# Attention with a modulated layer on one core: x transposed by the host's layout, and AV between the halves of K's projection

## The chip, the core and the metric

The kernel runs on one core of one Trainium2 chip (TensorE, VectorE = DVE, ScalarE = ACT, GpSimd = POOL, and SyncE = SP, which issues the transfers here). The metric is device time in microseconds (us): the median of the runs shown, smaller is better.

## The reference

For 128 batches of 128 tokens by 512 features, in float32: attention with 16 heads of 32 over the tokens and one image key (129 keys), causal, a residual, then a layer that mixes the tokens' reshaped rows with a weight modulated by the condition.

```python
qkv = x @ c_attn_w + c_attn_b                    # q, k, v: 512 columns each
k, v = concat([img @ uk_w.T + uk_b, k]), concat([img @ uv_w.T + uv_b, v])
attn = softmax(mask(q @ k.T / sqrt(32)))         # per head
x = x + (attn @ v) @ c_proj_w + c_proj_b
w = weight / sqrt(512) * y                       # per batch, then normalized by rows
x = x + einsum('boi,bil->bol', w, x.reshape(b, 512, 128)).reshape(b, 128, 512)
```

## The kernel before, in words

Two batches make a pair, and 64 pairs are worked through, with the program of each engine written out by hand: `step(p, back, ahead)` of every engine handles pair p, finishes pair p−1 (`back`: its AV, output projection and modulated layer), and prepares pair p+1 (`ahead`: its x, K and Q). The engines meet at semaphores only. Each float32 operand of a large matmul is split into a high part (`_hi`, kept by ACT) and the rest (`_lo`, kept by DVE), and three products are added (`three_products`, L677 to L679).

TensorE's step (L842): the four score groups of pair p, with V's projection in four parts of six matmuls between them (L751, L721); the transposes of x of pair p+1 (`transpose_x`, L671) behind the fourth score group, ahead of V's last part, into the PSUM tile A; AV of pair p−1 for its two batches (`attend`, L764); K of pair p+1 into A (`project_k`); the output projection of pair p−1 into B (`project_out`); Q of pair p+1 into B, whose second half waits for the second batch's first residual; then `modulated` of pair p−1 into A, which waits for `yx_lo` and for `k_lo`.

ACT's step (L442): four score evictions (L449), `keep_xT_hi` of pair p+1 (L363) from A, 32 exponentials (L389, each with an accumulator read) with the two `keep_aT_hi` (L476) of pair p−1 after the first 8 and the first 12, then `keep_k_hi` (four chunks L379 and the image column L382), two `keep_yx_hi` (L396), `keep_q_hi` (L371).

DVE's step (L624): the row maxima (L531) in four groups, with `keep_xT_lo` (L490) ahead of the fourth; `keep_v` (L524); two `keep_aT_lo` (L577); `invert_sum` of batch 0 (`rz`, L542); first residual 0 (L556); `invert_sum` 1; `transpose_blocks` 0 (L549); first residual 1; `keep_k_lo` (four chunks L501 and the image column L504); two `keep_yx_lo` (L490); `transpose_blocks` 1; `keep_q_lo` (L514); `demodulate` (L569).

POOL's step (L337): four causal selects (L342); `normalize` of batch 0 in four chunks (L322); `add_bias` (L334: x plus the projection's bias); `scale_y` of pair p−1, batch 0 (L311); two chunks of batch 1; `scale_y` batch 1; the other two chunks. A block transpose waits for all four chunks of its batch.

SP's queue (L273): store of pair p−2; the mask; `vrow` after `v_kept`; the load of x of pair p+2 once `add_bias` of pair p has read its slot; then for each batch `place_p` (four transfers of `pB` to DRAM) and `take_p` (one back into `pT`), which AV reads one step later.

Of the kernel before, what the change touches and what calls it, by code (L numbers as in the profile page):

```python
# [10 lines left out]
P = 128  # L11
NB = 128
PAIRS = NB // 2
# [39 lines left out]

def build(nc, x, cond, mask, wqkv, bqkv, wproj, bproj, uk_w, uk_b, uv_w, uv_b, l1w, out):
    x_v = x.rearrange("b s e -> s b e")
# [5 lines left out]
    with ExitStack() as ctx:  # L61
# [25 lines left out]
        vrow = sb("vrow", [P, 2, E])  # L87
        xin = sb("xin", [P, 2, 2, E])
        xb = sb("xb", [P, 2, 2, E])
# [45 lines left out]
        w_sq = flat_pB[1].rearrange("p (c d s) -> p c d s", c=NC, d=NC)  # L135
        uT = [v[:, 0, 0, :], v[:, 0, 1, :], xin[:, 1, 0, :], xin[:, 1, 1, :]]
        cond_nat, condT = cond_st[:, 0], cond_st[:, 1].rearrange("p (c b) -> p c b", c=NC)
# [17 lines left out]

        x_loaded = [sem(f"x_loaded{n}") for n in range(2)]
        mask_loaded = [sem(f"mask_loaded{n}") for n in range(2)]
        stored = [sem(f"stored{n}") for n in range(2)]
        vrow_loaded = sem("vrow_loaded")
        xt_done = sem("xt_done")  # L160
        xhi_done = sem("xhi_done")
# [46 lines left out]
        def _(sp):  # L208
            def load_x(p):
                sp.dma_start(xin[:, p.slot], x_v[:, bass.ds(p.batch(), 2), :]).then_inc(x_loaded[p.slot], 16)  # L210

# [9 lines left out]
            sp.dma_start(cond_nat, cond).then_inc(cond_loaded, 16)  # L221
            load_x(Pair(0))
            sp.dma_start(uk_nat, uk_w.rearrange("(o p) i -> p o i", p=P)).then_inc(uk_loaded, 16)
# [23 lines left out]
            sp.dma_start(vrow_dram, vrow_st).then_inc(vrow_stored, 16)  # L247
            sp.wait_ge(unit_done, VROW + 1)
            load_x(Pair(1))
            sp.wait_ge(vrow_stored, 16)  # L250
# [22 lines left out]
            def step(p, back, ahead):  # L273
                if p.k > 1:
                    store(p.at(-2))
                if ahead:
                    if back:
                        sp.wait_ge(max_done, p.at(-1).count(2, 2))
                    load_mask(p.at(1))
                    sp.wait_ge(v_kept, p.count(2, 2))  # L280
                    load_vrow(p.at(1))
                if p.k + 2 < PAIRS:
                    sp.wait_ge(xb_done, p.count(1, 1))
                    load_x(p.at(2))
                for b in range(2):
                    place_p(p, b)
                    take_p(p, b)

# [8 lines left out]
        def _(pool):  # L297
# [27 lines left out]
            def add_bias(p):  # L325

                pool.wait_ge(x_loaded[p.slot], p.dma())
                if p.k == 0:
                    pool.wait_ge(bias_loaded, 16 * 7)
                    pool.wait_ge(w_hi_done, NC + 1)  # L330
                    pool.wait_ge(w_lo_done, NC + 1)
                if p.k > 1:
                    pool.wait_ge(stored[p.slot], p.at(-2).dma())
                nc.gpsimd.tensor_tensor(xb[:, p.slot], xin[:, p.slot],  # L334
                                        pbias[:].unsqueeze(1).to_broadcast([P, 2, E]), ALU.add).then_inc(xb_done, 1)

            def step(p, back, ahead):  # L337
                for b in range(2):
                    for g in range(2):
                        pool.wait_ge(s_kept, p.count(4, 2 * b + g + 1))  # L340
                        s = S[b][:, 8 * g:8 * g + 8, 0:P]
                        nc.gpsimd.affine_select(out=s, in_=s, compare_op=ALU.is_ge, fill=mask_out, base=0,  # L342
                                                pattern=[[0, 8], [-1, P]], channel_multiplier=1)\
                            .then_inc(sel_done, 1)
                normalize(p, 0, range(NC))
                add_bias(p)
                if back:
                    scale_y(p.at(-1), 0)
                normalize(p, 1, range(0, 2))
                if back:  # L350
                    scale_y(p.at(-1), 1)
                normalize(p, 1, range(2, NC))

# [6 lines left out]
        def _(act):  # L360
            def keep_xT_hi(p):
                act.wait_ge(xt_done, p.count(2, 2))
                nc.scalar.activation(xT_hi[:, p.slot].rearrange("p e b t -> p b e t"),  # L363
                                     A[:].rearrange("p b (e t) -> p b e t", e=NC), ACT.Copy).then_inc(xhi_done, 1)

# [75 lines left out]

            def step(p, back, ahead):  # L442
                for n in range(4):
                    act.wait_ge(s_done, p.count(4, n + 1))
                    if back and n % 2 == 0:
                        act.wait_ge(blocks_done, p.at(-1).count(2, n // 2 + 1))
                    heads = slice(8 * (n % 2), 8 * (n % 2) + 8)
                    scores = att[:, :, 0:2 * KPAD].rearrange("p j (c k) -> p j c k", c=2)
                    nc.scalar.activation(S[n // 2][:, heads, :].rearrange("p (c j) k -> p j c k", c=2),  # L449
                                         scores[:, :, :, 0:KEYS], ACT.Copy, scale=QSCALE).then_inc(s_kept, 1)  # L450
                if ahead:
                    keep_xT_hi(p.at(1))
                exps(p, 0, range(0, 8))
# [5 lines left out]
                exps(p, 0, range(12, H))  # L459
                exps(p, 1, range(H))  # L460
                if ahead:
                    keep_k_hi(p.at(1))
                if back:
                    keep_yx_hi(p.at(-1), 0)
                    keep_yx_hi(p.at(-1), 1)
# [22 lines left out]
        def _(dve):  # L488
# [3 lines left out]
            def keep_xT_lo(p):  # L492
                dve.wait_ge(xhi_done, p.count(1, 1))
                splits_low(xT_lo[:, p.slot].rearrange("p e b t -> p b e t"), A[:].rearrange("p b (e t) -> p b e t", e=NC),
                           xT_hi[:, p.slot].rearrange("p e b t -> p b e t")).then_inc(xlo_done, 1)

# [126 lines left out]

            def step(p, back, ahead):  # L624
                row_max(p, 0, 0)
                row_max(p, 0, 1)
                row_max(p, 1, 0)
                if ahead:
                    keep_xT_lo(p.at(1))
                row_max(p, 1, 1)  # L630
# [8 lines left out]
                if back:  # L639
                    first_residual(p.at(-1), 0)  # L640
                invert_sum(p, 1)
                transpose_blocks(p, 0)
                if back:
# [25 lines left out]
        def _(pe):  # L669
# [11 lines left out]

            def transpose_x(p, back):
                pe.wait_ge(x_loaded[p.slot], p.dma())
                if back:
                    pe.wait_ge(klo_done, p.at(-1).count(1, 1))
                if p.k > 2:
                    pe.wait_ge(out_done, p.at(-3).count(2, 2))
                for b in range(2):
                    for c in range(NC):
                        last = transpose(A[:, b, P * c:P * c + P], xin[:, p.slot, b, P * c:P * c + P])  # L690
                    last.then_inc(xt_done, 1)

            def x_moving(p, n):
                return tuple(t[:, p.slot, n].rearrange("p b t -> p (b t)") for t in (xT_hi, xT_lo))

            def project_k(p):
                pe.wait_ge(xlo_done, p.count(1, 1))
                for c in range(NC):
                    w = slice(E + P * c, E + P * c + P)
                    last = three_products(columns(A, c), [((w_hi[:, n, w], w_lo[:, n, w]), x_moving(p, n))  # L700
                                                          for n in range(NC)])
                last.then_inc(k_done, 1)

# [22 lines left out]

            def scores_and_v(p, back, ahead):

# [12 lines left out]
                for n in range(4):  # L741
# [11 lines left out]
                    last.then_inc(s_done, 1)  # L753
                    if n == 3 and ahead:
                        transpose_x(p.at(1), back)
                    for _ in range(6):
# [46 lines left out]
            transposes(Y, [by_chunk[:, c, :] for c in range(NC)])  # L803
            transpose_x(Pair(0), 0)
            pe.wait_ge(uk_loaded, 16)
# [6 lines left out]
            pe.wait_ge(w_lo_done, NC)  # L812
            project_k(Pair(0))
            pe.wait_ge(uv_loaded, 16 * NC)
# [27 lines left out]
            def step(p, back, ahead):  # L842
                scores_and_v(p, back, ahead)
                if not back:
                    demod_sums(p)
                pe.wait_ge(s_kept, p.count(4, 4))
                if back:
                    for b in range(2):
                        attend(p.at(-1), b)
                if ahead:  # L850
                    project_k(p.at(1))
                if p.k == 1:
# [44 lines left out]
```

## Time and profile before

| | |
|---|---|
| median of 3 runs | 2548.8 us (2548.78 to 2554.53) |
| profiled execution | 2549.75 us |
| its span, first to last instruction | 2548.0 us |
| busy share of the span | TensorE 91%, weight loads 80%, DVE 74%, ACT 61%, POOL 42% |
| chain that ended last, by engine | ACT 41%, TensorE 36%, DVE 19% |
| DMA moved | 390 MB, 49.1% of 16 engines' span |

The profile is one execution taken by the hardware profiler. The span starts at 0 us; a row of the timeline gives start, duration, engine, line, operation, the tile written and the tiles read, and in brackets the idle time of the engine just before with what released it. Matmuls are pipelined, so their rows overlap; the distance from start to start is what one costs. Spans on POOL are rough.

### The profile page before, as it was taken

Reading aid. Unit: us, or ns where it says so; the run is one execution under the profiler, and the core shown is the slowest. Engines: PE = TensorE matmul, PEld = TensorE weight load, DVE = VectorE, ACT = ScalarE, POOL = GpSimd, SP = SyncE. Lnnn points to the kernel's source line nnn. Section 1 sums busy time; section 2 is a strip of 40 time slices with the busy share of each in tenths; the row PEclk is TensorE's granted clock in tenths of the full one; section 3 lists DMA queues with packets and bytes.
Section 4 is the critical chain, followed back from the end, with each engine's and each line's share of the span. In section 5 each row is a group of like instructions: output and inputs, shape, how many; then the busy total and the mean of one; then the engine's idle time right before and its main releaser. Section 6 shows DMA issues by size and latency. Waiting matters only on the chain.

```text
span 2548.0 us, 61813 instructions
## 1 busy us (share of the span) xinstructions
PE 2330.5 (91%) x23200; PEld 2049.3 (80%) x23200; DVE 1874.2 (74%) x6545; ACT 1555.6 (61%) x5668; POOL 1079.3 (42%) x969
## 2 busy tenths in 40 slices
PE   6799999999999999999999999999999999999995
PEld 6688888878888888888888888888888888888885
DVE  3677777787777777787777777777777777777774
ACT  4656756756756656656656656656656656657653
POOL 0334434444444444444444444344344344344342
PEclk8899999999999999999999999999999999999997
DMA  4355455454454454454454454454554554554553
GB/s 166 100 172 156 135 176 152 138 178 150 139 179 146 144 178 144 146 179 138 151 178 137 153 170 141 157 165 143 160 168 139 161 169 136 162 158 147 162 154 97
DMA packets 159516, 390.16 MB, mean 153 GB/s; under 512 B 16752, under 2 KB 33136, under 8 KB 142832
## 3 DMA queue, kind: packets, MB, share of 16 engines
q1 hardware_dynamic: 159216, 386.21, 49.1%
q8 instruction: 183, 3.00, 0.5%
q14 instruction: 117, 0.96, 0.1%
HBM read 218.11 MB, written 168.03 MB: 152 GB/s over the span
## 4 chain that ended last, share of the span: by engine, by line
ACT 41%; PE 36%; DVE 19%; issue 2%; DMA 1%; POOL 1%; SPq 0%; POOLq 0%; DVEq 0%; ACTq 0%
ACT S L389 31%; PE B L721 12%; PE att L751 8%; DVE pB L549 6%; PE A L677 5%; DVE yx_lo L490 5%; ACT aT_hi L476 5%; PE A L678 5%; PE A L679 5%; DVE k_lo L501 4%; ACT S L449 3%; ACT xT_hi L363 2%; DVE k_lo L504 2%; DVE xb L556 1%; POOL S L322 0%
## 5 line engine op out<-in xcount | busy, mean ns | idle before, releaser
L389 ACT ACTIVATE S<-S,nmax 128x129 f32<-128x129 f32 x2048 | 795.8, 413 | 1.0 <-DVE nmax L538 1.0
L322 POOL TENSOR_TENSOR S<-S,rz 128x512 f32<-128x512 f32 x512 | 520.3, 1043 | 537.5 <-DVE rz L542 537.5
L449 ACT ACTIVATE S<-att 128x1032 f32<-128x1032 f32 x256 | 266.1, 1039 | 748.5 <-PE att L751 748.5
L531 DVE CUSTOM_DVE_ANT_0 S<-S,maskb 128x129 f32<-128x129 f32 x2048 | 620.9, 368 | 138.0 <-POOL S L342 137.4
L342 POOL TENSOR_SCALAR_AFFINE_SELECT S<-S 128x1024 f32<-128x1024 f32 x256 | 284.1, 1110 | 892.7 <-ACT S L449 892.7
L389 ACT ACTIVATION_READ_ACCUMULATOR S<-S,nmax 128x1 f32 x2048 | 432.5, 211 | 0.0
L677 PE MATMUL A<-yx_hi,l_hi 128*128 128x256 f32 x1024 | 295.7, 289 | 111.8 <-DVE yx_lo L490 111.7
L677 PE MATMUL B<-xT_hi,w_hi 128*128 128x256 f32 x1024 | 295.6, 289 | 42.9 <-DVE xb L556 42.6
L677 PE MATMUL A<-xT_hi,w_hi 128*128 128x256 f32 x1024 | 295.9, 289 | 22.6 <-DVE w_lo L490 11.5
L677 PEld LDWEIGHTS A<-yx_hi,l_hi 128*128 128x128 f32 x1024 | 195.1, 191 | 123.6 <-issue 111.9
L549 DVE STREAM_TRANSPOSE pB<-S 128x2048 f32<-128x2048 f32 x128 | 291.4, 2277 | 1.1 <-POOL S L322 0.9
L678 PE MATMUL A<-yx_lo,l_hi 128*128 128x256 f32 x1024 | 290.5, 284 | 0.0
L679 PE MATMUL A<-yx_hi,l_lo 128*128 128x256 f32 x1024 | 290.1, 283 | 0.0
L679 PE MATMUL A<-xT_hi,w_lo 128*128 128x256 f32 x1024 | 289.0, 282 | 0.0
L678 PE MATMUL A<-xT_lo,w_hi 128*128 128x256 f32 x1024 | 288.8, 282 | 0.0
L678 PE MATMUL B<-xT_lo,w_hi 128*128 128x256 f32 x1024 | 288.6, 282 | 0.0
L679 PE MATMUL B<-xT_hi,w_lo 128*128 128x256 f32 x1024 | 287.9, 281 | 0.0
L677 PEld LDWEIGHTS B<-xT_hi,w_hi 128*128 128x128 f32 x1024 | 193.4, 189 | 57.8 <-DVE xb L556 55.2
L721 PE MATMUL B<-w_hi,xT_hi 128*128 128x512 f32 x512 | 228.2, 446 | 0.0
L677 PEld LDWEIGHTS A<-xT_hi,w_hi 128*128 128x128 f32 x1024 | 193.5, 189 | 39.1 <-DVE xT_lo L490 24.9
L556 DVE TENSOR_TENSOR xb<-B,xb 128x512 f32<-128x512 f32 x128 | 86.0, 672 | 179.1 <-PE B L679 179.1
L569 DVE SCALAR_TENSOR_TENSOR xb<-A,dnorm,xb 128x128 f32<-128x128 f32 x512 | 143.2, 340 | 93.6 <-PE A L679 93.6
(102 smaller groups left out, 5706.7 us busy)
## 6 DMA issues: line engine op xcount, KB each, us to landing
p_blocks<-pB SPq DMA_DIRECT2D x512, 256.0 KB, 4.8
pT<-p_blocks SPq DMA_DIRECT2D x128, 1024.0 KB, 5.9
xin<-in_x SPq DMA_DIRECT2D x64, 512.0 KB, 3.6
vrow<-v_rows SPq DMA_DIRECT2D x64, 512.0 KB, 3.6
out<-xb SPq DMA_DIRECT2D x64, 512.0 KB, 6.8
maskb<-in_mask_Bx1x1xS_ff SPq DMA_DIRECT2D x64, 128.0 KB, 6.8
S<-in_L_cond_c_attn_w SPq DMA_DIRECT2D x2, 768.0 KB, 8.5
pB<-in_L_cond_uk_w SPq DMA_DIRECT2D x1, 1024.0 KB, 7.5
```

Source lines behind the costliest of these rows:

```text
L322: nc.gpsimd.tensor_tensor(s, s, rz[:, b, heads].unsqueeze(2).to_broadcast([P, HC, P]), ALU.mult).then_inc(norm_done, 1)
L342: nc.gpsimd.affine_select(out=s, in_=s, compare_op=ALU.is_ge, fill=mask_out, base=0, pattern=[[0, 8], [-1, P]], channel_multiplier=1)\
L389: last = nc.scalar.activation(S[b][:, h, :], S[b][:, h, :], ACT.Exp, bias=nmax[:, b, h:h + 1], accum_out=zsum[:, b, h:h + 1])
L449: nc.scalar.activation(S[n // 2][:, heads, :].rearrange("p (c j) k -> p j c k", c=2), scores[:, :, :, 0:KEYS], ACT.Copy, scale=QSCALE).the ...
L531: last = nc.vector.tensor_tensor_reduce(out=S[b][:, h, :], in0=S[b][:, h, :], in1=maskb[:, p.slot, b, :], scale=1.0, scalar=LOWEST, op0=AL ...
L549: nc.vector.transpose(pB[b][:].rearrange("p j h q -> p h j q"), S[b][:, :, 0:P]).then_inc(blocks_done, 1)
L569: last = nc.vector.scalar_tensor_tensor(out=x1, in0=columns(unit, d)[:, P * b:P * b + P], scalar=dnorm[:, q.batch() + b, d:d + 1], in1=x1, ...
L677: nc.tensor.matmul(out_ap, l_h, r_h, start=(i == 0), stop=False)
L678: nc.tensor.matmul(out_ap, l_h, r_l, start=False, stop=False)
L679: last = nc.tensor.matmul(out_ap, l_l, r_h, start=False, stop=(i == n - 1))
L721: last = nc.tensor.matmul(B[:, b, :], left, right, start=(n == m == 0), stop=(n == NC - 1 and m == 2))
L751: last = nc.tensor.matmul(att[:, j, to], q[rows, c, b, :], k[rows, c, b, :], start=(m == 0), stop=(m == 2))
```

## The change

The host also hands over x transposed (`in_xt`: one row of 1024 numbers per pair and partition), so x has two inputs: `xin`, in x's own layout, with one buffer in place of two, for the bias addition; and `xT`, one buffer, read by `keep_xT_hi` and `keep_xT_lo`. TensorE transposes no x. `project_k` is split into two halves: the first stands behind the scores and V, the second behind AV. `keep_xT_hi` and `keep_xT_lo` stand first in their engines' steps. On ACT the first `keep_yx_hi` stands ahead of `keep_k_hi`. On DVE `transpose_blocks` 0 stands ahead of the second `invert_sum`. On POOL `scale_y` 0 follows the first batch's chunks, `scale_y` 1 follows one chunk of the second batch, and `add_bias` is last. On SP the transposed x of pair p+2 is loaded after `xlo_done` of pair p+1, and x of pair p+1 between `place_p` and `take_p` of batch 1, after `xb_done`.

```diff
             def load_x(p):
-                sp.dma_start(xin[:, p.slot], x_v[:, bass.ds(p.batch(), 2), :]).then_inc(x_loaded[p.slot], 16)
+                sp.dma_start(xin[:], x_v[:, bass.ds(p.batch(), 2), :]).then_inc(x_loaded, 16)
+            def load_xt(p):
+                sp.dma_start(xT[:].rearrange("p c b t -> p (c b t)"), xt[p.k]).then_inc(xt_loaded, 16)
...
                 if p.k + 2 < PAIRS:
+                    sp.wait_ge(xlo_done, p.at(1).count(1, 1))
+                    load_xt(p.at(2))
+                place_p(p, 0)
+                take_p(p, 0)
+                place_p(p, 1)
+                if ahead:
                     sp.wait_ge(xb_done, p.count(1, 1))
-                    load_x(p.at(2))
-                for b in range(2):
-                    place_p(p, b)
-                    take_p(p, b)
+                    load_x(p.at(1))
+                take_p(p, 1)
...
                 normalize(p, 0, range(NC))
+                if back:
+                    scale_y(p.at(-1), 0)
+                normalize(p, 1, range(0, 1))
+                if back:
+                    scale_y(p.at(-1), 1)
+                normalize(p, 1, range(1, NC))
                 add_bias(p)
-                if back:
-                    scale_y(p.at(-1), 0)
-                normalize(p, 1, range(0, 2))
-                if back:
-                    scale_y(p.at(-1), 1)
-                normalize(p, 1, range(2, NC))
...
             def keep_xT_hi(p):
-                act.wait_ge(xt_done, p.count(2, 2))
-                nc.scalar.activation(xT_hi[:, p.slot].rearrange("p e b t -> p b e t"),
-                                     A[:].rearrange("p b (e t) -> p b e t", e=NC), ACT.Copy).then_inc(xhi_done, 1)
+                act.wait_ge(xt_loaded, p.count(16, 16))
+                if p.k > 1:
+                    act.wait_ge(v_done, p.at(-2).count(2, 2))
+                nc.scalar.activation(xT_hi[:, p.slot], xT[:], ACT.Copy).then_inc(xhi_done, 1)
...
             def step(p, back, ahead):
+                if ahead:
+                    keep_xT_hi(p.at(1))
                 for n in range(4):
...
-                if ahead:
-                    keep_xT_hi(p.at(1))
                 exps(p, 0, range(0, 8))
...
                 exps(p, 1, range(H))
+                if back:
+                    keep_yx_hi(p.at(-1), 0)
                 if ahead:
                     keep_k_hi(p.at(1))
                 if back:
-                    keep_yx_hi(p.at(-1), 0)
                     keep_yx_hi(p.at(-1), 1)
...
             def step(p, back, ahead):
+                if ahead:
+                    keep_xT_lo(p.at(1))
                 row_max(p, 0, 0)
                 row_max(p, 0, 1)
                 row_max(p, 1, 0)
-                if ahead:
-                    keep_xT_lo(p.at(1))
...
+                transpose_blocks(p, 0)
                 invert_sum(p, 1)
-                transpose_blocks(p, 0)
...
-            def project_k(p):
+            def project_k(p, half):
                 pe.wait_ge(xlo_done, p.count(1, 1))
+                if p.k > 0:
+                    pe.wait_ge(klo_done, p.at(-1).count(1, 1))
+                if p.k > 2:
+                    pe.wait_ge(out_done, p.at(-3).count(2, 2))
-                for c in range(NC):
+                for c in range(2 * half, 2 * half + 2):
...
-                    if n == 3 and ahead:
-                        transpose_x(p.at(1), back)
...
             def step(p, back, ahead):
-                scores_and_v(p, back, ahead)
+                scores_and_v(p, back)
                 if not back:
                     demod_sums(p)
+                if ahead:
+                    project_k(p.at(1), 0)
                 pe.wait_ge(s_kept, p.count(4, 4))
                 if back:
                     for b in range(2):
                         attend(p.at(-1), b)
                 if ahead:
-                    project_k(p.at(1))
+                    project_k(p.at(1), 1)
```

## Rows read from the trace of the kernel before

**Rows 1.** The waits of TensorE (who waited for whom: us in total, times, longest).

```profile
PE att L764 <- DMA pT<-p_blocks: 10.3, 7, 6.5
```

**Rows 2.** The chain that ended last, one step (start us, us, what).

```profile
1029.01 1.00 ACT xT_hi L363
1030.00 3.08 ACT S L389 x16
```

**Rows 3.** The timeline of TensorE, one step.

```profile
1013.90 0.36 PE L677 MATMUL A<-yx_hi,l_hi 128*128 128x256 f32 x1 [1.67 <-DVE yx_lo L490]
...
1027.85 1.09 PE L671 MATMUL A<-ident,xin 128*128 128x128 f32 x8
1028.69 0.48 PE L721 MATMUL B<-w_hi,xT_hi 128*128 128x512 f32 x1
...
1030.26 1.95 PE L764 MATMUL att<-pT,v 128*32 128x128 f32 x64
1032.37 0.39 PE L677 MATMUL A<-xT_hi,w_hi 128*128 128x256 f32 x1
...
1038.17 0.39 PE L677 MATMUL B<-wp_hi,aT_hi 128*128 128x512 f32 x1
...
1052.26 0.36 PE L677 MATMUL A<-yx_hi,l_hi 128*128 128x256 f32 x1 [1.67 <-DVE yx_lo L490]
```

**Rows 4.** The timeline of ACT, the same step.

```profile
1032.99 1.11 ACT L476 ACTIVATE aT_hi<-att,vimgT 128x128 fp32r<-128x128 f32 x4
...
1044.27 1.56 ACT L379 ACTIVATE k_hi<-A,kbias 128x256 fp32r<-128x256 f32 x4
1045.69 0.24 ACT L382 ACTIVATE k_hi<-kimgT 128x8 fp32r<-128x8 f32 x1
...
1049.00 0.63 ACT L396 ACTIVATE yx_hi<-yx 128x512 fp32r<-128x512 f32 x1 [2.36 <-POOL yx L311]
1049.53 0.82 ACT L371 ACTIVATE aT_hi<-B,qbias 128x256 fp32r<-128x256 f32 x2
```

**Rows 5.** The timeline of POOL, the same step.

```profile
1038.57 4.04 POOL L322 TENSOR_TENSOR S<-S,rz 128x512 f32<-128x512 f32 x4 [8.41 <-DVE rz L542]
1042.57 2.40 POOL L334 TENSOR_TENSOR xb<-xin,pbias 128x1024 f32<-128x1024 f32 x1
...
1048.92 2.04 POOL L322 TENSOR_TENSOR S<-S,rz 128x512 f32<-128x512 f32 x2
```

**Rows 6.** The timeline of DVE, the same step.

```profile
1023.05 0.30 DVE L531 CUSTOM_DVE_ANT_0 S<-S,maskb 128x129 f32<-128x129 f32 x1 [2.05 <-POOL S L342]
...
1031.10 1.21 DVE L490 TENSOR_TENSOR xT_lo<-A,xT_hi 128x1024 fp32r<-128x1024 f32 x1
...
1038.24 0.25 DVE L542 RECIPROCAL rz<-zsum 128x16 f32<-128x16 f32 x1 [0.42 <-ACT S L389]
...
1044.59 2.25 DVE L549 STREAM_TRANSPOSE pB<-S 128x2048 f32<-128x2048 f32 x1
...
1047.35 1.63 DVE L501 SCALAR_TENSOR_TENSOR k_lo<-A,kbias,k_hi 128x256 fp32r<-128x256 f32 x4
1048.90 1.10 DVE L504 TENSOR_TENSOR k_lo<-kimgT,k_hi 128x8 fp32r<-128x8 f32 x1
...
1049.91 1.60 DVE L490 TENSOR_TENSOR yx_lo<-yx,yx_hi 128x512 fp32r<-128x512 f32 x1
```

**Rows 7.** Timelines of DVE, POOL and TensorE in two other steps.

```profile
742.46 0.77 DVE L504 TENSOR_TENSOR k_lo<-kimgT,k_hi 128x8 fp32r<-128x8 f32 x1
...
1432.39 0.17 DVE L504 TENSOR_TENSOR k_lo<-kimgT,k_hi 128x8 fp32r<-128x8 f32 x1
...
1432.47 1.54 DVE L490 TENSOR_TENSOR yx_lo<-yx,yx_hi 128x512 fp32r<-128x512 f32 x1
...
1433.43 1.49 POOL L322 TENSOR_TENSOR S<-S,rz 128x512 f32<-128x512 f32 x1
...
1435.60 0.36 PE L677 MATMUL A<-yx_hi,l_hi 128*128 128x256 f32 x1 [1.51 <-DVE yx_lo L490]
```

More of the change, by code:

```diff
@@ L51, in batch, with build @@
         return 2 * self.k
-def build(nc, x, cond, mask, wqkv, bqkv, wproj, bproj, uk_w, uk_b, uv_w, uv_b, l1w, out):
+def build(nc, x, xt, cond, mask, wqkv, bqkv, wproj, bproj, uk_w, uk_b, uv_w, uv_b, l1w, out):
     x_v = x.rearrange("b s e -> s b e")
@@ L87, in build @@
         vrow = sb("vrow", [P, 2, E])
-        xin = sb("xin", [P, 2, 2, E])
+        xin = sb("xin", [P, 2, E])
+        xT = sb("xT", [P, NC, 2, P])
         xb = sb("xb", [P, 2, 2, E])
@@ L135, in build @@
         w_sq = flat_pB[1].rearrange("p (c d s) -> p c d s", c=NC, d=NC)
-        uT = [v[:, 0, 0, :], v[:, 0, 1, :], xin[:, 1, 0, :], xin[:, 1, 1, :]]
+        uT = [v[:, 0, 0, :], v[:, 0, 1, :], v[:, 1, 0, :], v[:, 1, 1, :]]
         cond_nat, condT = cond_st[:, 0], cond_st[:, 1].rearrange("p (c b) -> p c b", c=NC)
@@ L153, in build @@
         dn_step, dn_root = sem("dn_step"), sem("dn_root")
-        x_loaded = [sem(f"x_loaded{n}") for n in range(2)]
+        x_loaded, xt_loaded = sem("x_loaded"), sem("xt_loaded")
         mask_loaded = [sem(f"mask_loaded{n}") for n in range(2)]
@@ L159, in build @@
         vrow_loaded = sem("vrow_loaded")
-        xt_done = sem("xt_done")
         xhi_done = sem("xhi_done")
@@ L221, in _ @@
             sp.dma_start(cond_nat, cond).then_inc(cond_loaded, 16)
-            load_x(Pair(0))
+            load_xt(Pair(0))
             sp.dma_start(uk_nat, uk_w.rearrange("(o p) i -> p o i", p=P)).then_inc(uk_loaded, 16)
@@ L247, in _ @@
             sp.dma_start(vrow_dram, vrow_st).then_inc(vrow_stored, 16)
-            sp.wait_ge(unit_done, VROW + 1)
-            load_x(Pair(1))
+            load_x(Pair(0))
+            sp.wait_ge(xlo_done, 1)
+            load_xt(Pair(1))
             sp.wait_ge(vrow_stored, 16)
@@ L325, in add_bias @@
             def add_bias(p):
-                pool.wait_ge(x_loaded[p.slot], p.dma())
+                pool.wait_ge(x_loaded, p.count(16, 16))
                 if p.k == 0:
@@ L333, in add_bias @@
                     pool.wait_ge(stored[p.slot], p.at(-2).dma())
-                nc.gpsimd.tensor_tensor(xb[:, p.slot], xin[:, p.slot],
+                nc.gpsimd.tensor_tensor(xb[:, p.slot], xin[:],
                                         pbias[:].unsqueeze(1).to_broadcast([P, 2, E]), ALU.add).then_inc(xb_done, 1)
@@ L345, in step @@
                 normalize(p, 0, range(NC))
-                add_bias(p)
                 if back:
                     scale_y(p.at(-1), 0)
-                normalize(p, 1, range(0, 2))
+                normalize(p, 1, range(0, 1))
                 if back:
                     scale_y(p.at(-1), 1)
-                normalize(p, 1, range(2, NC))
+                normalize(p, 1, range(1, NC))
+                add_bias(p)
             run_pairs(step)
@@ L493, in keep_xT_lo @@
                 dve.wait_ge(xhi_done, p.count(1, 1))
-                splits_low(xT_lo[:, p.slot].rearrange("p e b t -> p b e t"), A[:].rearrange("p b (e t) -> p b e t", e=NC),
-                           xT_hi[:, p.slot].rearrange("p e b t -> p b e t")).then_inc(xlo_done, 1)
+                splits_low(xT_lo[:, p.slot], xT[:], xT_hi[:, p.slot]).then_inc(xlo_done, 1)
             def keep_k_lo(p):
@@ L680, in three_products, with x_moving @@
                 return last
-            def transpose_x(p, back):
-                pe.wait_ge(x_loaded[p.slot], p.dma())
-                if back:
+            def x_moving(p, n):
+                return tuple(t[:, p.slot, n].rearrange("p b t -> p (b t)") for t in (xT_hi, xT_lo))
+            def project_k(p, half):
+                pe.wait_ge(xlo_done, p.count(1, 1))
+                if p.k > 0:
                     pe.wait_ge(klo_done, p.at(-1).count(1, 1))
@@ L687, in transpose_x @@
                     pe.wait_ge(out_done, p.at(-3).count(2, 2))
-                for b in range(2):
-                    for c in range(NC):
[L690 to L694, printed above, removed]
-            def project_k(p):
-                pe.wait_ge(xlo_done, p.count(1, 1))
-                for c in range(NC):
+                for c in range(2 * half, 2 * half + 2):
                     w = slice(E + P * c, E + P * c + P)
@@ L701, in project_k @@
                                                           for n in range(NC)])
-                last.then_inc(k_done, 1)
+                if half:
+                    last.then_inc(k_done, 1)
             def project_q(p, back):
@@ L725, in project_v, with scores_and_v @@
                             yield
-            def scores_and_v(p, back, ahead):
+            def scores_and_v(p, back):
                 v_steps = project_v(p)
@@ L803, in _ @@
             transposes(Y, [by_chunk[:, c, :] for c in range(NC)])
-            transpose_x(Pair(0), 0)
             pe.wait_ge(uk_loaded, 16)
@@ L812, in _ @@
             pe.wait_ge(w_lo_done, NC)
-            project_k(Pair(0))
+            for half in range(2):
+                project_k(Pair(0), half)
             pe.wait_ge(uv_loaded, 16 * NC)
@@ L892 @@
         args.append(nc.dram_tensor(f"in_{name}", a.shape, _mybir.dt.from_np(a.dtype), kind="ExternalInput").ap())
+        if name == 'x':
+            t = a.reshape(PAIRS, 2, P, NC, P).transpose(0, 4, 3, 1, 2)
+            arrays["in_xt"] = _np.ascontiguousarray(t.reshape(PAIRS, P, NC * 2 * P))
+            args.append(nc.dram_tensor("in_xt", (PAIRS, P, NC * 2 * P), _mybir.dt.float32, kind="ExternalInput").ap())
     args.append(nc.dram_tensor("out_0", (NB, P, E), _mybir.dt.float32, kind="ExternalOutput").ap())
```

## The prediction

> **What bounds the kernel now.** I read the page first: TensorE is busy for nine tenths of the span, which by itself would say that removing TensorE work pays. The waits by engine come next; they say who is late. Then the chain of waits over one pair step, and last the timeline of each engine over the same step. The steps repeat: the first matmul of `modulated` starts at 1013.90 and the next one at 1052.26 [rows 3], so one step takes 38.36 us, and 62 of the 64 steps (all but the first and the last) have this form. I work out one step and multiply.
>
> The reader is to see a loop in those rows. `modulated`, the four score groups and V's first three parts run on TensorE without a gap to 1027.85. Then the chain goes over to ACT: the last score eviction, `xT_hi` for 1.00 us, then the exponentials [rows 2], with the two `aT_hi` copies between them. When the second half's exponentials are done, DVE runs the first block transpose, first residual, `k_lo` and the two `yx_lo` splits, and only then may `modulated` start: it stood idle for 1.67 us, released by `yx_lo` [rows 3]. So TensorE is waiting at the end of each step, and 0.84 us less matmul work does not come off by itself. What counts is when ACT starts its first `aT_hi` copy (1032.99) [rows 4], and how long it takes from there to `modulated`. The first `rz` follows at 1038.24 [rows 6]; I call that instant R. Before, `modulated` starts at R+14.02. The change acts on both parts.
>
> **First part: up to R.** The transposes go: V's last part starts at 1027.85 in place of 1028.69 [rows 3], 0.84 us earlier. It lasts 1.57 us (1028.69 to 1030.26), so it ends at 1029.42. There AV used to start. Now half of K's projection stands in front: the whole took 5.80 us (1032.37 to 1038.17), its half 2.90. AV starts at 1032.32 instead of 1030.26, 2.06 us later. AV for both batches takes 2.11 us, the first one 1.06, and with some 0.1 us for its last matmul to land (an estimate from rows of 0.3 us per matmul) the first `aT_hi` can start at 1033.48.
>
> On ACT `xT_hi` leaves the place behind the evictions, and the exponentials start about 1 us earlier (near 1029.0 in place of 1030.00). The eight in front of `aT_hi` take 3.08 us [rows 2] and end near 1032.1. ACT then waits 1.4 us for AV. Where it was the work of ACT that set the time of `aT_hi`, it is now TensorE's order. From 1032.99 to 1033.48 is **0.49 us later**: the ACT time that the host's layout freed is more than given back by the half projection ahead of AV. R moves by the same 0.49 us, since all from `aT_hi` to R stays on ACT in its order. K's second half and `project_out` follow AV without a wait: `project_out` comes at 1037.33 (1032.32 + 2.11 + 2.90), and its first operand needs ACT's four copies (1.11 us from 1033.48 [rows 4]) and DVE's four behind them, done before 1036; the second batch has a further half of `project_out` as cover.
>
> **What is moved at no cost.** `xT_hi` now stands ahead of the score evictions, where ACT idles for several us while `modulated` runs. `xT_lo` moves from the middle of the row maxima, where it took 1.21 us, to the front, where DVE idled 2.05 us for POOL's select [rows 6]. Its input is now in SBUF; it may then have to share with that select, as `yx_lo` does below, which I bound by 0.3 us, what is left of it when the select is due; if this cover went, the first exponential would be late by that much, and ACT waits 1.4 us later anyhow. On SP's queue the load of transposed x waits for `xlo_done` of the next pair, which has come long before `v_kept` ahead of it; the plain x load waits for the bias addition between the two `place_p`/`take_p` halves, which has ended by then. Each step loads 512 KB more. Only 7 AV matmuls waited for `pT`, 10.3 us in all [rows 1], and AV moves 2.06 us later, so I take nothing for transfers; a `pT` later by less than that is hidden.
>
> **Second part: from R to `modulated`.** POOL normalizes the first batch from R+0.33 to R+4.37 [rows 5]. Then it no longer runs the bias addition (2.40 us) but `scale_y` (its start R+4.33). DVE does the first block transpose as soon as POOL is done, R+4.40, instead of at R+6.35 behind the second `rz`. It takes 2.25 us [rows 6], so the second `rz` comes at R+6.65 (before: R+6.18). POOL follows 0.33 us later, as at R: chunk 0 of the second batch at R+6.98, `scale_y` R+7.98, chunk 1 R+8.98, chunk 2 R+9.98, chunk 3 R+10.98 (1.00 us each).
>
> On ACT the place of `k_hi` (1044.27, R+6.03) goes to the first `yx_hi`, 0.53 us from start to the next start [rows 4], so `k_hi` starts at R+6.56 and its image column ends 1.66 us later (1044.27 to 1045.93), at R+8.22. DVE can begin `k_lo` at R+8.25 (before: 1047.35, R+9.11), and 1.55 us later, R+9.80, comes the small `k_lo` image column [rows 6]. From here two engines meet. This column (8 elements) took 1.10 us at 1048.90: POOL's chunk had started at 1048.92 [rows 5], and DVE's instruction with both inputs in SBUF stood until it ended. `yx_lo` then stood behind the next chunk, 1.60 us at 1049.91 [rows 6]. This repeats in nearly every step.
>
> What happens when DVE is already waiting when a chunk ends is shown by two steps that fell differently [rows 7]. At 742.46 the column waited 0.6 us and went through at the boundary of two chunks. At 1432.39 it passed in 0.17 us; `yx_lo` then waited from 1432.47 for the current chunk, ran, and held back the next chunk (1433.43, 1.49 us long); the second `yx_lo` ran behind that one. So they take turns. After the change the column (R+9.80) is there 0.18 us before chunk 2 (R+9.98), thus waiting when chunk 1 ends, and I take it to go through. Then it is the step of 1432: chunk 2 runs, `yx_lo`, chunk 3, `yx_lo`. There `modulated` started at 1435.60, 2.17 us after the start of the held chunk. Here that chunk is chunk 3 at R+10.98, so `modulated` starts at R+13.15 in place of R+14.02: **0.87 us earlier**. Q's second half, which waits for the first residual behind the second `rz`, has 2.9 us of work like half of K and is through by R+11, so TensorE is free before that.
>
> **The sum.** 0.49 − 0.87 = −0.38 us a step, times 62 is −23.6 us. At the start I take nothing (the first x load only changes its layout). At the end the bias addition leaves POOL's queue ahead of the last pair's chunks, 2.40 us, of which the later `rz` takes some back: −1 us. The profiled execution took 2549.75 us, 0.95 above the median shown. 2549.75 − 24.6 gives **2525 us**. Bounds from the same rows: AV's first result may come 0.1 earlier or 0.2 later, which is 2519 to 2537; beside other small shifts I put this case at 2510 to 2540.
>
> **Rivals.** (a) *Slower: the bias addition comes between the two `yx_lo`.* If the column is 0.15 us later or POOL as much earlier than I put it, it meets chunk 2 as at 1048.90, where a lead of 0.02 us was not enough. It goes through at R+11.02, loses to chunk 3 once more, the first `yx_lo` ends 1.60 us after R+10.98, and POOL's next is the bias addition: it waits for `yx_lo` to about R+12.45 and then holds the second `yx_lo` for its 2.40 us, to R+14.85. From a chunk's end (1434.92) to `modulated` (1435.60) it was 0.68 us [rows 7], which gives R+15.53: 1.51 + 0.49 = 2.00 us a step, 2549.75 + 124 = 2674 us. For it speaks that the margin is 0.18 us on a sum of ten rows; against it, that both times come from R and the lead is nine times that of before. The Trainium skill, page "SBUF — State Buffer", section "Who interferes with whom", says that issue order decides who blocks, and that the winner holds the pair for the whole instruction. By that rule alone the column would have passed at 1048.90, where it started first by its row; the measurement differs, so at a lead of hundredths I go by the rows. Chance 0.14.
>
> (b) *Nothing is left.* AV or the ACT order is later by another 0.3 us, or the first block transpose by as much, and gain and loss cancel: 2541 to 2557 us. For it speaks that 0.38 is the difference of two terms that were each put together from several rows. Chance 0.12; a further 0.04 for a loss of the same kind up to 2570.
>
> (c) *`yx_lo` gets in right behind the column, ahead of chunk 2.* Then chunk 2 is the held one (R+9.98) and `modulated` comes at R+12.15: −1.87 + 0.49, −1.38 us a step, 2549.75 − 86 = 2464 us. Against it: behind the column at 742.46 and at 1048.90 POOL's chunk came first. Chance 0.05.
>
> **How the numbers follow.** The forecast has 0.65. A measurement of this kernel can tell some 0.3% (7.6 us) from no change. Faster: 0.65 + 0.05 = 0.70; same 0.12; slower 0.04 + 0.14 = 0.18. The range leaves out (a) and (c), 0.19 together, and takes in the forecast's bounds and (b): 2495 to 2570, reaching below 2510 for a transpose or a first `aT_hi` that comes a few tenths earlier than I put it.
>
> **What would show it.** Right: no transposes of x in the timeline; an ACT wait of about 1.4 us for AV ahead of the first `aT_hi`, which stands about 19.6 us after the first `modulated` matmul (before 19.09); the second `rz` 6.6 us behind the first; one chunk of some 1.5 us between two `yx_lo`; a step of 38.0 us; TensorE still waiting for `yx_lo`. Wrong: a `yx_lo` of about 2.9 us under the bias addition (then a), two `yx_lo` that end more than a microsecond earlier (then c), AV waiting for `pT`, or ACT not waiting for AV at all.

## The result and the profile after

| | before | changed |
|---|---|---|
| median | 2549.32 us (2548.78 to 2554.53, 4 runs) | 2459.73 us (2458.89 to 2466.57, 4 runs) |
| ratio to before | | 0.965, 95% interval 0.9628 to 0.9672 |
| span of the profiled execution | 2548.0 us | 2458.7 us |
| one step, median | 38.35 us | 36.98 us |
| first `modulated` matmul to the first `rz` (R) | 24.33 us | 24.78 us |
| R to the next `modulated` | 14.02 us | 12.20 us |

The change is 3.5% faster, 90 us where 25 were forecast, and below the range. The span is some 89 us shorter: 2.9 lie ahead of the first `modulated` (131.9 us before, 129.0 after; over the profiles of all runs this varies from 124.5 to 133.2), 83.2 in the 61 steps up to the third last `modulated`, 3.1 behind it. The last two lines of the table are the two parts of the forecast. The first part went as foreseen, 0.45 us lost where 0.49 were put down. The second part gained 1.82 us where 0.87 were put down. That single term is all but 0.04 us of the miss in a step: 1.37 us gained instead of 0.38.

First the waits of TensorE and of ACT in the changed kernel (us in total, times, longest).

```profile
PE A L686 <- DVE yx_lo L500: 110.0, 64, 5.4
PE B L686 <- DVE xb L565: 27.8, 60, 0.5
...
PE att L765 <- DMA pT<-p_blocks: 8.7, 4, 6.7
...
ACT aT_hi L486 <- PE att L765: 99.3, 63, 10.3
```

The last row was hardly there before (17.9 us, 2 times). ACT now waits for AV in every step. The `pT` row answers to [rows 1]: transfers did not become late, though 512 KB more are loaded in a step. And TensorE still waits for `yx_lo` ahead of every `modulated`, as long as before (there 111.7 us, 63 times): taking the transposes away left it as idle as it was.

The timelines of TensorE and ACT over one step of the changed kernel; they answer to [rows 3, 4].

```profile
979.53 0.36 PE L686 MATMUL A<-yx_hi,l_hi 128*128 128x256 f32 x1 [1.63 <-DVE yx_lo L500]
...
994.97 0.28 PE L686 MATMUL A<-xT_hi,w_hi 128*128 128x256 f32 x1
...
997.90 1.96 PE L765 MATMUL att<-pT,v 128*32 128x128 f32 x64
...
1016.51 0.36 PE L686 MATMUL A<-yx_hi,l_hi 128*128 128x256 f32 x1 [1.63 <-DVE yx_lo L500]
```

```profile
999.05 1.15 ACT L486 ACTIVATE aT_hi<-att,vimgT 128x128 fp32r<-128x128 f32 x4 [1.34 <-PE att L765]
...
1010.34 0.65 ACT L405 ACTIVATE yx_hi<-yx 128x512 fp32r<-128x512 f32 x1
1010.86 1.57 ACT L388 ACTIVATE k_hi<-A,kbias 128x256 fp32r<-128x256 f32 x4
1012.29 0.25 ACT L391 ACTIVATE k_hi<-kimgT 128x8 fp32r<-128x8 f32 x1
```

Half of K stands from 994.97 to 997.90, 2.93 us (2.90 forecast). ACT's first `aT_hi` comes 19.52 us after `modulated` (19.09 before) and waited 1.34 us for AV (1.4 forecast).

The timelines of DVE and POOL in the same step, from R (1004.31) on; they answer to [rows 5, 6].

```profile
1004.31 0.26 DVE L551 RECIPROCAL rz<-zsum 128x16 f32<-128x16 f32 x1 [0.40 <-ACT S L398]
...
1008.73 2.31 DVE L558 STREAM_TRANSPOSE pB<-S 128x2048 f32<-128x2048 f32 x1 [2.25 <-POOL S L330]
1010.96 0.21 DVE L551 RECIPROCAL rz<-zsum 128x16 f32<-128x16 f32 x1
...
1012.57 1.66 DVE L510 SCALAR_TENSOR_TENSOR k_lo<-A,kbias,k_hi 128x256 fp32r<-128x256 f32 x4 [0.85 <-ACT k_hi L391]
1014.14 0.18 DVE L513 TENSOR_TENSOR k_lo<-kimgT,k_hi 128x8 fp32r<-128x8 f32 x1
1014.24 0.68 DVE L500 TENSOR_TENSOR yx_lo<-yx,yx_hi 128x512 fp32r<-128x512 f32 x1
...
1014.84 1.52 DVE L500 TENSOR_TENSOR yx_lo<-yx,yx_hi 128x512 fp32r<-128x512 f32 x1
```

```profile
1011.25 1.04 POOL L330 TENSOR_TENSOR S<-S,rz 128x512 f32<-128x512 f32 x1 [1.56 <-DVE rz L551]
1012.25 1.04 POOL L319 TENSOR_TENSOR yx<-xb,ysc 128x512 f32<-128x512 f32 x1
...
1013.25 1.04 POOL L330 TENSOR_TENSOR S<-S,rz 128x512 f32<-128x512 f32 x1
1014.25 1.57 POOL L330 TENSOR_TENSOR S<-S,rz 128x512 f32<-128x512 f32 x1
1015.78 1.49 POOL L330 TENSOR_TENSOR S<-S,rz 128x512 f32<-128x512 f32 x1
```

Until 1014.24 every instant is within 0.06 us of the forecast: second `rz` R+6.65 (R+6.65), chunk 0 R+6.94 (R+6.98), `k_lo` R+8.26 (R+8.25), image column R+9.83 (R+9.80). Then the order differs. The column was not held, and the first `yx_lo` (0.68 us, not 1.60) went ahead of chunk 2, which is the held one: it lasts 1.57 us from 1014.25, where 1.04 is usual. `modulated` starts 12.20 us after R. This is rival (c), R+12.15.

### The profile page after: what moved, and what is told of

It reads as the page before. It is cut to its first block, busy times and chain, and to the rows that moved or that the text cites. A ratio compares the mean times of both kernels' runs of the same rounds, so it can differ in the third digit from the quotient of the medians.

```text
span 2458.7 us, 60978 instructions
## 1 busy us (share of the span) xinstructions
PE 2274.4 (93%) x22688; PEld 2006.5 (82%) x22688; DVE 1831.8 (75%) x6545; ACT 1552.7 (63%) x5668; POOL 1150.0 (47%) x969
## 3 DMA queue, kind: packets, MB, share of 16 engines
q8 instruction: 179, 2.93, 0.5%
## 4 chain that ended last, share of the span: by engine, by line
PE 51%; ACT 35%; DVE 11%; issue 1%; DMA 1%; POOL 1%; SPq 0%; POOLq 0%; DVEq 0%
ACT S L398 24%; PE B L724 16%; PE att L754 9%; PE A L686 8%; PE A L687 7%; PE A L688 7%; ACT aT_hi L486 6%; DVE yx_lo L500 5%; DVE k_lo L510 4%; ACT k_hi L388 4%; PE att L765 3%; ACT yx_hi L405 1%; DVE k_lo L513 0%; DMA S<-in_L_cond_c_attn_w 0%; POOL S L330 0%
## 5 line engine op out<-in xcount | busy, mean ns | idle before, releaser
L330 POOL TENSOR_TENSOR S<-S,rz 128x512 f32<-128x512 f32 x512 | 580.6, 1160 | 665.1 <-DVE rz L551 665.1
L350 POOL TENSOR_SCALAR_AFFINE_SELECT S<-S 128x1024 f32<-128x1024 f32 x256 | 291.7, 1139 | 609.9 <-ACT S L460 609.8
L686 PEld LDWEIGHTS A<-yx_hi,l_hi 128*128 128x128 f32 x1024 | 194.4, 190 | 121.7 <-issue 111.7
L586 DVE SCALAR_TENSOR_TENSOR aT_lo<-att,vimgT,aT_hi 128x128 fp32r<-128x128 f32 x512 | 144.1, 344 | 104.4 <-ACT aT_hi L486 98.3
L486 ACT ACTIVATE aT_hi<-att,vimgT 128x128 fp32r<-128x128 f32 x512 | 146.5, 376 | 99.3 <-PE att L765 99.3
```

The source lines that it names most:

```text
L330: nc.gpsimd.tensor_tensor(s, s, rz[:, b, heads].unsqueeze(2).to_broadcast([P, HC, P]), ALU.mult).then_inc(norm_done, 1)
L486: last = nc.scalar.activation(aT_hi[:, b, c, :], att[:, b, P * c:P * c + P], ACT.Identity, bias=vimgT[:, p.batch() + b, c:c + 1])
L686: nc.tensor.matmul(out_ap, l_h, r_h, start=(i == 0), stop=False)
```

## The experiments

**Where the gain lies: two halves of the change.** `e1_tail` is the kernel before with only the later orders (x transposed by TensorE, K in one piece); `e2_head` is the changed kernel without them. Their edits are the hunks of the change on POOL, ACT (`yx_hi`) and DVE (`transpose_blocks`); in `e1_tail` the x load also moves between the last `place_p` and `take_p`.

> The kernel before (TensorE still transposes x, K in one piece behind AV), with only the later orders of the change: bias addition last on POOL, scale_y as in the change, first block transpose ahead of the second rz, first yx_hi ahead of k_hi. Theory A (all of the gain lies between the first rz and modulated, 14.02 us before and 12.20 us after, and half of K ahead of AV costs 0.45 us): first rz stays at 24.33 us, modulated 12.2 us behind it, a step of 36.5 us, 2436 us, faster than the whole change. Theory B (the gain is the work taken from TensorE and ACT: 0.84 us of transposes and 0.92 us of xT_hi, less 0.45): nothing of it is here, 2540 to 2555 us.

Measured: 2439.09 us, ratio 0.9578 (0.9563 to 0.9592). From the first `modulated` matmul to R it is 24.33 us, from R to the next `modulated` 12.20.

> The changed kernel with the later orders undone on POOL, ACT (yx_hi behind k_hi) and DVE (second rz ahead of the first block transpose): x from the host's layout and AV between K's halves remain. Theory A: first rz at 24.8 us, modulated 14.0 us behind it, a step of 38.8 us, 2577 us, slower than before. Theory B: the work that went is still gone, 2460 to 2475 us.

Measured: 2574.04 us, ratio 1.0104 (1.0089 to 1.0119). To R it is 24.79 us, from R to `modulated` 14.01.

Both came some 3 us from theory A, and theory B falls, although its sum (0.84 + 0.92 − 0.45 = 1.31) nearly gives the measured 1.37. The later orders alone are worth more than the whole change; the host's layout with half of K ahead of AV, alone, costs 1%.

**What half of K ahead of AV costs.** `e3_av_first`:

```diff
-                if ahead:
-                    project_k(p.at(1), 0)
                 pe.wait_ge(s_kept, p.count(4, 4))
...
                 if ahead:
-                    project_k(p.at(1), 1)
+                    for half in range(2):
+                        project_k(p.at(1), half)
```

> The changed kernel with both halves of K's projection behind AV. Theory A: ACT no longer waits 1.35 us for AV, all behind moves by it, a step of 35.6 us, 2376 us, with TensorE waiting for less than 1 us in a step. Rival: AV has stood behind half of K because the transfers of pT are not there before; then AV waits for pT, and the step stays between 36.3 and 37.5 us, 2420 to 2495 us.

Measured: 2407.59 us, ratio 0.9447 (0.9427 to 0.9467). Neither number: the median step is 35.52 us as expected, but the mean is 36.10. TensorE's waits show why.

```profile
PE att L765 <- DMA pT<-p_blocks: 54.1, 35, 8.2
PE A L686 <- DVE yx_lo L500: 35.8, 38, 5.6
```

AV is now early enough for `pT` to be late in about half of the steps: the rival is there too, in part. R comes 23.32 us after `modulated`, against 24.78 in the changed kernel, so the half of K ahead of AV costs 1.46 us a step. Against `e1_tail` (24.33, x transposed by TensorE) it is 1.01 us earlier, about the 1.00 us of `xT_hi` on ACT: the host's layout does pay, and the half of K gives away more than it brought. In `e9_av_first_x_late` the load of x stands behind `take_p(p, 1)`, not ahead of it; in `e11_loads_late` the store and the mask load move as well, behind the `vrow` and transposed x loads.

> AV ahead of all of K (as in e3_av_first), and x in its own layout is loaded behind take_p of the second batch instead of ahead of it. If that load delays pT, the 54 us in which AV waited for pT in e3_av_first fall below 20 us, 2360 to 2380 us. Rival (pT is late for other traffic or for the transfer before it): 2400 to 2412 us, as e3_av_first.

Measured: 2369.91 us, ratio 0.9303 (0.9286 to 0.9319).

```profile
PE A L686 <- DVE yx_lo L500: 61.5, 64, 5.4
...
PE att L765 <- DMA pT<-p_blocks: 7.1, 1, 7.1
```

One wait for `pT` is left, near the end (at 2345.2 us). The x load alone was in the way.

> As e9_av_first_x_late, and the store of the pair before last and the mask load go behind the vrow and transposed x loads, out of the stretch in which pT lands. If traffic beside pT is what makes it late: AV waits for pT less than 5 us after the start, a step of 35.5 us throughout, 2355 to 2370 us. Rival (p_blocks and pT themselves take as long as that): no better than e9_av_first_x_late.

Measured: 2369.25 us, ratio 0.9301 (0.9285 to 0.9316): the same as `e9_av_first_x_late`; the other loads did no harm. These two beat both kernels: 7.0% below the kernel before, 3.7% below the changed one.

**What lies between R and `modulated`.** Three orders were changed there. `e4_yx_after_k` undoes ACT's, `e7_dve_undone` DVE's, `e8_bias_early` puts `add_bias` back behind the first batch's chunks.

> The changed kernel with both yx_hi behind k_hi again, so k_lo and its image column come 0.53 us earlier. Theory A (turns between DVE and POOL decide): the column now waits for chunk 1 of the second batch, chunk 2 then goes ahead of the first yx_lo as at 742.46 in the trace of before, modulated comes 13.15 us behind the first rz, a step of 37.9 us, 2518 us, slower by 59 us although DVE's work is ready earlier. Rival (the chain of k_hi, k_lo, yx_lo is what the order shortened): the same or up to 0.5 us a step faster, 2429 to 2462 us.

Measured: 2458.15 us, ratio 0.9653 (0.9639 to 0.9668). A miss for theory A: the same time. DVE and POOL in one step:

```profile
1011.51 0.70 DVE L512 TENSOR_TENSOR k_lo<-kimgT,k_hi 128x8 fp32r<-128x8 f32 x1
1012.13 0.68 DVE L499 TENSOR_TENSOR yx_lo<-yx,yx_hi 128x512 fp32r<-128x512 f32 x1
```

```profile
1011.13 1.05 POOL L330 TENSOR_TENSOR S<-S,rz 128x512 f32<-128x512 f32 x1
...
1012.13 1.57 POOL L330 TENSOR_TENSOR S<-S,rz 128x512 f32<-128x512 f32 x1
```

The column came earlier and waited for chunk 1, as expected. But `yx_lo`, behind it, still went ahead of chunk 2 (1.57 us, held). So "they take turns" is too simple: DVE got two in a row. And 0.5 us gained on `k_lo` bought nothing, because `yx_lo` stands behind the end of chunk 1 either way.

> The changed kernel with DVE's order undone: second rz ahead of the first block transpose. Theory A: the first residual of the second batch comes at R+8.5 behind the transpose, POOL's second scale_y waits for it until R+9.2, k_lo starts at R+9.1, the column comes to R+10.7, and modulated to R+13.4 if yx_lo goes ahead of the next chunk (2537 us), to R+14.3 if not (2593 us). Rival (DVE's order is hidden): 2460 us.

Measured: 2551.78 us, ratio 1.0014 (1.0004 to 1.0023). R to `modulated` is 13.52 us (13.4 expected, with `yx_lo` ahead of the chunk), so DVE's order is worth 1.3 us a step: all of the gain of the whole change. TensorE stands idle in another place as well, ahead of Q's second half, which waits for the residual behind the transpose:

```profile
PE B L686 <- DVE xb L565: 137.5, 62, 2.6
```

```profile
1083.40:1086.70 3.30, 3.30 (x17) 3.21 (x16) 2.77 (x4) 1.26 (x4) 3.30 (x3) 0.50 0.94 233
```

Behind this idle time of some 2.2 us the granted clock is 0.50 in half of the steps (here from 1083.40 us on, in the column after POOL's). It costs little here: the mean step is 38.40 us, the median 38.30.

> The changed kernel with the bias addition back behind the first batch's chunks, all else as changed. Theory A: the first scale_y ends at R+7.7 instead of R+5.4, so the first yx_hi and k_hi come 1.7 us later, the column to R+11.5, modulated to R+14.0, a step of 38.8 us, 2573 us: slower than the kernel before. Rival (the bias addition's place is hidden): 2460 us.

Measured: 2641.93 us, ratio 1.0363 (1.0348 to 1.0378). R to `modulated` is 14.02 us as expected, so POOL's order is worth 1.8 us. The two orders don't add: with both undone, `e2_head`, R to `modulated` is 14.01 us too. Only a third of the steps take 38.79 us, though; nearly all others take 40.3. The cause is the clock, shown in the next experiment.

**What decides the order of DVE and POOL.** `e5_small_op` puts one small instruction between the `k_lo` chunks and the column:

```diff
+                nc.vector.tensor_scalar(probe[:], kbias[:], -1.0, None, ALU.mult)
                 nc.vector.tensor_tensor(
                     k_lo[:, :, :, IMG].rearrange("p c b -> p b c"),
```

> The changed kernel with one small DVE instruction (128x4, one input) between the four k_lo chunks and their image column, so the column comes some 0.1 us later, just as POOL's chunk 2 starts instead of 0.1 us ahead of it. Theory A (turns decide): the column misses its turn, the bias addition comes between the two yx_lo, modulated 15.5 us behind the first rz, a step of 40.3 us, 2660 us. Rival (the wait for POOL is a matter of how much work POOL has, not of who comes first by a tenth): the op costs what it lasts, 0.1 us a step, 2466 us.

Measured: 2577.19 us, ratio 1.0111 (1.006 to 1.0162). The four runs lie between 2565 and 2590 us. Neither number: an op of 0.09 us a step made the kernel 117 us slower, but less than theory A's 2660 us. DVE and POOL in one step:

```profile
1063.84 0.17 DVE L514 TENSOR_SCALAR probe<-kbias 128x4 f32<-128x4 f32 x1
1063.93 0.16 DVE L515 TENSOR_TENSOR k_lo<-kimgT,k_hi 128x8 fp32r<-128x8 f32 x1
...
1064.02 1.53 DVE L501 TENSOR_TENSOR yx_lo<-yx,yx_hi 128x512 fp32r<-128x512 f32 x1
```

```profile
1063.95 1.05 POOL L331 TENSOR_TENSOR S<-S,rz 128x512 f32<-128x512 f32 x1
...
1064.96 1.48 POOL L331 TENSOR_TENSOR S<-S,rz 128x512 f32<-128x512 f32 x1
```

The column still slipped in, 0.02 us ahead of chunk 2, but `yx_lo` came 0.07 us behind its start and waited for it. This is the order that the prediction had forecast for the change, and its price: R to `modulated` is 13.13 us (R+13.15 forecast). The steps that go no further take 37.91 us, as forecast (38.0). But 41 of 61 take 39.2 to 40.7. The first `modulated` matmul of one such step, and the stretches around it (behind the length: PE, PEld, DVE, ACT, POOL busy, the granted clock, the DMA share, GB/s), show it:

```profile
1027.89 0.55 PE L688 MATMUL A<-yx_hi,l_hi 128*128 128x256 f32 x1 [2.55 <-DVE yx_lo L501]
```

```profile
1026.00:1027.90 1.90, 0.01 (x1) 0.04 (x1) 1.90 (x3) 1.17 (x2) 1.90 (x2) 0.90 0.41 110
1027.90:1029.00 1.10, 1.10 (x5) 1.10 (x6) 1.10 (x1) 0.00 (x0) 1.10 (x1) 0.50 0.70 97
1029.00:1030.50 1.50, 1.50 (x9) 1.50 (x8) 1.50 (x3) 0.00 (x0) 0.99 (x1) 0.50 0.80 333
...
1031.00:1034.00 3.00, 3.00 (x27) 3.00 (x27) 1.63 (x6) 0.00 (x0) 0.00 (x0) 1.00 0.96 307
```

TensorE had been idle for 2.55 us ahead of this `modulated`; then the granted clock was 0.50, its lower level of 1.2 GHz, for about 3 us, and a matmul came every 0.21 us instead of 0.12. It does not always fall: ahead of a step of 37.91 us TensorE idled as long, and the clock stayed at 1.00:

```profile
834.04 0.36 PE L688 MATMUL A<-yx_hi,l_hi 128*128 128x256 f32 x1 [2.56 <-DVE yx_lo L501]
```

```profile
834.00:837.00 3.00, 2.96 (x25) 2.99 (x26) 3.00 (x4) 0.00 (x0) 2.15 (x1) 1.00 0.59 161
```

In `e8_bias_early` TensorE idles 3.45 us there and the granted clock is at 0.50 too, again in 41 of 61 steps; in the changed kernel it idles 1.63 us and the clock stays at 1.00 in all 61.

`e6_scale_later` moves the second `scale_y` behind two chunks of the second batch (`range(0, 2)` and `range(2, NC)`), `e10_chunk_order` runs the chunks as 0, 1, 3, 2 (`(1, 3, 2)` for `range(1, NC)`), and `e12_chunk_follows` is the kernel before with a small POOL addition behind its last chunk.

> The changed kernel with the second scale_y behind two chunks of the second batch instead of one. POOL's instants of work stay, only the instruction ahead of the column's turn is a scale_y and no chunk, as in the kernel before. Theory A (the lead of 0.1 us decides): the same, 2460 us within 0.3%. Rival (the kind of POOL's instruction or its place in the row decides): the column loses as before, the bias addition comes between, 2660 us, or yx_lo loses once, 2518 us.

Measured: 2457.83 us, ratio 0.9645 (0.963 to 0.9659): the kind of POOL's instruction ahead of the column does not matter.

> The changed kernel with POOL's chunks of the second batch in the order 0, 1, 3, 2: the chunk that yx_lo meets is the fourth (heads 12 to 15), with the third behind it. In the traces so far yx_lo went ahead of the third chunk (with the fourth behind it) and stood behind the fourth (the last), both at leads of about a hundredth of a microsecond. Theory C (which chunk it is, its place in memory, decides): yx_lo now stands behind it, modulated comes at R+13.15, a step of 37.9 us or more, 2518 us and up. Theory D (the place in POOL's row decides: another chunk follows): the same as the change, 2460 us within 0.3%.

Measured: 2459.81 us, ratio 0.9655 (0.9637 to 0.9673): which chunk it is does not matter. Theory C falls.

> The kernel before with one small POOL addition (128x4) behind its last chunk, so the chunk that yx_lo meets is no longer the last of POOL's row. Theory D (an instruction that follows in POOL's row decides): the first yx_lo now goes ahead of that chunk (0.68 us instead of 1.60), the chunk is held (1.57 us) and the second yx_lo stands behind it: the two end within 0.1 us of where they did, so the time is the same within 0.5%, 2540 to 2560 us. Rival (something else of the change decides): the first yx_lo still lasts 1.60 us, and the time is the same too.

Measured: 2547.74 us, ratio 0.9995 (0.9986 to 1.0005). In the 41 steps where the first `yx_lo` starts within 0.02 us of the last chunk, it still lasts 1.60 us and stands behind it (in most others POOL's third chunk had started 0.02 to 0.06 us ahead of it). Theory D, that any following instruction decides, falls as well; a whole chunk behind the last one was not tried.

## Why the prediction was wrong

The steps, in the order of the prediction. **The loop, and that transposes are not on it**: right. TensorE idles 1.63 us ahead of `modulated` after the change, 1.67 before. **Half of K ahead of AV, +0.49 us**: right, +0.45; `e2_head` shows it without the later orders (24.79 us to R), `e3_av_first` its reverse (R comes at 23.32 us). **Moves at no cost**: right for `xT_hi`, `xT_lo` and the loads with AV where the change puts it; `e3_av_first` shows that the x load is not free once AV is 2.9 us earlier. **From R to the column**: right to 0.06 us. **Start and end**: 6.0 us gained where 1 was put down.

**The step that failed** is "Then it is the step of 1432: chunk 2 runs, `yx_lo`, chunk 3, `yx_lo`". The chunk ran behind `yx_lo`, not ahead of it, and R to `modulated` was 12.20 us instead of 13.15. I had taken from [rows 7] that POOL's chunk comes first when DVE's next instruction becomes ready at the same instant as the chunk. Further rows of the same two steps show that neither was this case:

```profile
742.15 1.04 POOL L322 TENSOR_TENSOR S<-S,rz 128x512 f32<-128x512 f32 x1
743.15 1.59 DVE L490 TENSOR_TENSOR yx_lo<-yx,yx_hi 128x512 fp32r<-128x512 f32 x1
...
1432.41 2.50 POOL L322 TENSOR_TENSOR S<-S,rz 128x512 f32<-128x512 f32 x2
```

At 742.46 the column waited for the third chunk (742.15), so the chunk that went ahead of `yx_lo` at 743.15 was the last of the row. At 1432.47 it was the third, but it had started 0.06 us ahead of `yx_lo`. `e5_small_op` shows that the price of this order was right, 13.13 us, and that a `yx_lo` 0.07 us behind the third chunk's start gets it. So the size of the term hung on a hundredth of a microsecond, and I gave 0.65 to one side and 0.05 to the other. The rows could not bear that. Besides, the forecast's order would have cost more than its 2525 us: in `e5_small_op`, which has this order, TensorE idles 2.55 us, the granted clock falls in 41 of 61 steps, and the time is 2577 us. That TensorE's wait has a price beyond its length was nowhere in the sum.

Rival (a), the bias addition between the two `yx_lo`, was not seen in any run; even with the column 0.02 us ahead of the chunk (`e5_small_op`) it was not held.

The Trainium skill, page "SBUF — State Buffer", section "Who interferes with whom", says that a DVE instruction with two inputs in SBUF contends with a GpSimd instruction that reads SBUF, and that issue order decides which of them blocks. The rows agree that one is held for most of the other (1.52 and 1.57 us instead of 0.68 and 1.04). In `e5_small_op` (0.07 us behind: held) and in the changed kernel (0.01 us ahead: first) they agree on the order too. In the kernel before and in `e8_bias_early` `yx_lo` starts a hundredth ahead of the chunk too, and stands behind it; there the measurement differs:

```profile
1085.58 0.19 DVE L513 TENSOR_TENSOR k_lo<-kimgT,k_hi 128x8 fp32r<-128x8 f32 x1
1085.69 1.59 DVE L500 TENSOR_TENSOR yx_lo<-yx,yx_hi 128x512 fp32r<-128x512 f32 x1
...
1085.70 1.04 POOL L330 TENSOR_TENSOR S<-S,rz 128x512 f32<-128x512 f32 x1
```

These are rows of `e8_bias_early`; in the changed kernel, with the same lead, the column at 1014.14 is followed by a `yx_lo` of 0.68 us.

What stays open is why. The outcome itself follows the chunk's place in POOL's row without an exception: where `yx_lo` and the chunk start within 0.02 us of each other, DVE goes first against the third chunk in all 61 such steps of each of nine kernels, and POOL against the last chunk in all of four (60 steps of the kernel before, 46 of `e2_head`, 61 of `e8_bias_early`, 41 of `e12_chunk_follows`). In those nine the bias addition stands behind the chunks and in the four ahead of them, so no run parts this from the place of the chunk. It is not which heads the chunk holds (`e10_chunk_order`), not the kind of instruction ahead (`e6_scale_later`), not whether DVE's column had to wait (`e4_yx_after_k`), and not that nothing follows on POOL (`e12_chunk_follows`). It also stays open why the column was held with a lead of 0.02 us in the kernel before (1.10 us) and not in `e5_small_op` (0.16 us).

## What to carry to other kernels

Work out a step as a loop of instants and ask which two of them meet within a tenth of a microsecond: there, in this kernel, the order is worth a whole instruction of the other engine, and a forecast must give both sides a real chance. A sum of removed work that happens to match the gain proves nothing; run each half of a change alone, as here, where the smaller-looking reorderings were worth more than all of it, and half of K ahead of AV cost more than the host's layout brought. When a stage is made earlier, look at the transfer that feeds it and at what was put into its queue ahead of it.

## What the runs showed of the hardware

In `e5_small_op` an idle of TensorE of 2.55 us ahead of `modulated` was followed by about 3 us or more at a granted clock of 0.50 in 41 of 61 steps, and by 1.00 in the others; in the changed kernel, with 1.63 us, it stayed at 1.00 in all. So 0.9 us more of waiting cost, beside itself, 1.3 to 2.8 us in the steps where the clock fell (37.91 against 39.2 to 40.7). The second surprise is the size of a near tie: one DVE instruction of 128x4, 0.09 us from start to start, cost 117 us in all.
